# Second block's first norm: tiles 16 to 31 taken eight ticks later, 15 ticks placed between the first attention steps

### Which function is being tuned?

```python
# ... first block: linear attention and experts, x is its output ...
h = _layernorm(x, axis=-1) * (1 + ca) + sa          # modulated norm, 32 tiles of 128 rows
x = x + ga * _L1_attn_ref(h, w_qkvw, w_out)

def _L1_attn_ref(x, w_qkvw, w_out):                 # H = 16, G = 4, DIM = 256, HD = 4
    qkvw = x @ w_qkvw
    chunks = jnp.split(qkvw, G, axis=-1)
    subs = [jnp.split(t, G, axis=-1) for t in chunks]
    q, k, v, w = (jnp.concatenate([subs[i][j] for i in range(4)], axis=0) for j in range(4))
    ...                                             # 16 x 16 attention per row between "heads"
    attn = jax.nn.softmax(q @ k.swapaxes(-2, -1) * HD ** (-0.5), axis=-1)
    o = (attn @ v).swapaxes(1, 2).reshape(B, S, dim)
    return o * w.reshape(B, S, dim) @ w_out
# ... second norm, experts of the second block ...
```

### Which lines change?

The norm's stages from the normalising on, for tiles 16 to 31, come eight ticks later than before (`norm_at`); the moments of all tiles stay in their ticks. The norm thus has 50 ticks (0 to 49) where it had 42. The four turnings of chunk 0 stand in ticks 29 to 32, one in each, and the first products in ticks 33 and 34 (before: 37 and 38). Ticks 0 to 34 run ahead of the steps; the 15 ticks 35 to 49 are put between them: three ahead of step 0 and four behind each of steps 0, 1 and 2. Tiles from 21 on are transposed into `ps6` alone, since `ps7` then serves the steps, so each such transposition waits for the tile just before it to be read. The diff:

```diff
@@ -455,11 +455,27 @@
         OWv = OW.rearrange("(t p r) f -> t p (r f)", p=128, r=4)
 
         N_FIRST, N_SECOND, N_THIRD, N_FOURTH, N_FIFTH, N_PROJECT = 5, 6, 7, 8, 9, 13
-        N_TICKS = NT + N_FIFTH + 1
-
-        T_TURN, T_START = range(N_PROJECT + 17, N_PROJECT + 24, 2), NT + 6
-
-        N_HI = NT // 2
+        N_HI, N_SHIFT, N_RING = NT // 2, 8, 21
+        N_TICKS = NT + N_SHIFT + N_FIFTH + 1
+
+        T_TURN, T_START = range(N_PROJECT + 16, N_PROJECT + 20), N_PROJECT + 21
+
+        def norm_at(t, stage):
+
+            n = t - stage
+            if n >= N_HI:
+                n -= N_SHIFT
+                return n if N_HI <= n < NT else -1
+            return n
+
+        def turned_in(n):
+            return ps[6 + n % 2 if n < N_RING else 6]
+
+        def ticks_after(q):
+
+            first = T_START + 1
+            return {-1: range(first, first + 3), 0: range(first + 3, first + 7), 1: range(first + 7, first + 11),
+                    2: range(first + 11, N_TICKS)}.get(q, ())
         s["n_hp"] = s["silu"]
 
         def merge_tile(n):
@@ -1248,17 +1264,17 @@
                     for b in (2 * p, 2 * p + 1):
                         m = gate(1, 1, ps[p % 2][:, 256 * (b % 2):], b)
                     m.then_inc(s["gw_ps"], 1)
-                n = t - N_SECOND
+                n = norm_at(t, N_SECOND)
                 if 0 <= n < NT:
                     if n % 2:
                         pe.wait_ge(s["n_xa"], n // 2 + 1)
                     else:
                         pe.wait_ge(s["n_xn"], n // 2 + 1)
                     if n >= 2:
-                        by, k = vr_by(n - 2)
+                        by, k = vr_by(n - 2 if n < N_RING else n - 1)
                         pe.wait_ge(s[by], k)
                     for kk in range(2):
-                        m = e.transpose(ps[6 + n % 2][:, kk * 128:(kk + 1) * 128], xnr[n % 4][:, kk * 128:(kk + 1) * 128], ident[:, :])
+                        m = e.transpose(turned_in(n)[:, kk * 128:(kk + 1) * 128], xnr[n % 4][:, kk * 128:(kk + 1) * 128], ident[:, :])
                     m.then_inc(s["n_xT"], 1)
                 n = t - N_PROJECT
                 if 0 <= n < 16:
@@ -1331,7 +1347,7 @@
             pe.wait_ge(s["y"], M[0].NS)
             pe.wait_ge(s["su"], 4 * M[0].NG)
             pe.wait_ge(s["um"], 4 * M[0].NG)
-            for t in range(N_TICKS):
+            for t in range(T_START + 1):
                 merge_tick(t)
             def out_turn(n):
                 k = out_slot(n)[0]
@@ -1371,6 +1387,8 @@
                 mm(o, ident[:, :], X[:, out_tile(n), :], False, True).then_inc(s["pd_ps"], 1)
 
             scores(0)
+            for t in ticks_after(-1):
+                merge_tick(t)
             less_max(0)
             scores(1)
             for q in range(NQ):
@@ -1388,6 +1406,8 @@
                     out_project(n)
                 for n in out_at(q, O_TURN):
                     out_turn(n)
+                for t in ticks_after(q):
+                    merge_tick(t)
                 if q == NQ - 1:
                     pe.wait_ge(s["e_sb"], NQ - 1)
                     scale_rows(1, 0)
@@ -1963,7 +1983,7 @@
 
 
             def merge_tick(t):
-                n = t - N_THIRD
+                n = norm_at(t, N_THIRD)
                 if 0 <= n < NT and n % 2 == 0:
                     b = merge_tile(n) // 4
                     dve.wait_ge(s["n_xT"], n + 1)
@@ -1971,14 +1991,14 @@
                     if n >= 4:
                         dve.wait_ge(s["n_lo"], n - 3)
                     for kk in range(2):
-                        e.tensor_scalar(vr1[n % 4][:, kk, :], ps[6 + n % 2][:, kk * 128:(kk + 1) * 128], modT[:, 1, 2 + kk, b:b + 1],
+                        e.tensor_scalar(vr1[n % 4][:, kk, :], turned_in(n)[:, kk * 128:(kk + 1) * 128], modT[:, 1, 2 + kk, b:b + 1],
                                         modT[:, 1, kk, b:b + 1], ALU.mult, ALU.add).then_inc(s["n_vd"], 1)
                 n = t - 2
                 if 0 <= n < NT and n % 4 == 3:
                     g = n // 4
                     factor(16 + g, four(rstd[:, :], g))
                     minus_mean(16 + g, four(stat[:, :, 0], g), four(rstd[:, :], g), four(nmr[:, :], g))
-                n = t - N_FIRST
+                n = norm_at(t, N_FIRST)
                 if 0 <= n < NT and n % 2 == 0:
                     dve.wait_ge(s["rs_v"], 16 + n // 4 + 1)
                     if n >= 4:
@@ -2375,9 +2399,9 @@
                     if n >= 4:
                         act.wait_ge(s["n_lo"], n - 3)
                     for kk in range(2):
-                        e.activation(vr1[n % 4][:, kk, :], ps[6 + n % 2][:, kk * 128:(kk + 1) * 128], ACT.Identity,
+                        e.activation(vr1[n % 4][:, kk, :], turned_in(n)[:, kk * 128:(kk + 1) * 128], ACT.Identity,
                                      bias=modT[:, 1, kk, b:b + 1], scale=modT[:, 1, 2 + kk, b:b + 1]).then_inc(s["n_v"], 1)
-                n = t - N_FIRST
+                n = norm_at(t, N_FIRST)
                 if 0 <= n < NT and n % 2:
                     i = merge_tile(n)
                     act.wait_ge(s["nmr"], 8 + n // 4 + 1)
@@ -2434,7 +2458,7 @@
                 if q >= 2:
                     act.wait_ge(s["vm"], vm_n[q - 2])
                 elif q == 1:
-                    act.wait_ge(s["n_v"], NT)
+                    act.wait_ge(s["n_v"], N_RING - 1)
                 e.activation(ps[EB[q % 2]][:, :], ps[2 + q % 3][:, :], ACT.Exp, scale=0.5).then_inc(s["e_ps"], 1)
 
             def powers_beside(q):
@@ -2768,14 +2796,14 @@
 
 
             def merge_tick(t):
-                n = t - N_FOURTH
+                n = norm_at(t, N_FOURTH)
                 if N_HI <= n < NT:
                     by, k = vr_by(n)
                     pool.wait_ge(s[by], k)
                     e.tensor_copy(place1(HF[n // 16][0], n), vr1[n % 4].rearrange("p k (h t) -> p k h t", h=4)).then_inc(s["n_hp"], 1)
                 if t == T_START:
                     products(1)
-                n = t - N_FIFTH
+                n = norm_at(t, N_FIFTH)
                 if 0 <= n < NT:
                     if n < N_HI:
                         pool.wait_ge(s["n_hi"], n + 1)
```

### What does the profiler show before the change?

How to read it: one execution, slowest core, us unless ns; L and a number is a source line. 1 busy time by engine, 2 the same in 40 slices (tenths; PEclk the granted TensorE clock), 3 DMA queues, 4 the chain that set the end, 5 groups by cost and what they waited for, 6 DMA issues and landing times.

```text
span 1739.1 us, 38135 instructions
## 1 busy us (share of the span) xinstructions
PE 1523.6 (88%) x13596; PEld 1141.6 (66%) x13596; DVE 1170.0 (67%) x1825; ACT 891.8 (51%) x2193; POOL 1227.7 (71%) x1024
## 2 busy tenths in 40 slices
PE   6699999986999999999999967777787767699998
PEld 5455666565788888888888843333333226599997
DVE  7678898987454554544555557999999999533332
ACT  6768878753343443443444355545445436354553
POOL 4647777733376676676788637999999996466664
PEclk9899999996799999999999977989999978599999
DMA  6013444318245445444465470011111245388885
GB/s 219 17 34 114 147 129 145 120 40 319 85 98 121 122 100 123 121 98 121 110 183 158 101 225 7 1 31 31 40 31 43 91 152 194 140 266 258 257 253 153
DMA packets 148048, 217.34 MB, mean 125 GB/s; under 512 B 48904, under 2 KB 108576, under 8 KB 142752
## 3 DMA queue, kind: packets, MB, share of 16 engines
q1 hardware_dynamic: 115296, 132.26, 23.7%
q0 software_dynamic: 32576, 82.63, 19.3%
HBM read 143.23 MB, written 71.61 MB: 124 GB/s over the span
## 4 chain that ended last, share of the span: by engine, by line
PE 57%; POOL 20%; DVE 8%; issue 5%; DMA 4%; ACT 1%; POOLq 0%; DVEq 0%; ACTq 0%; SPq 0%
PE ps L826 54%; POOL BIG L2522 16%; DVE BIG L1416 4%; DMA BIG<-HB,BIG 4%; PE ps L943 1%; DVE BIG L2029 1%; PE ps L1124 1%; POOL BIG L2707 1%; POOL BIG L2706 1%; ACT BIG L2077 1%; POOL out L2696 1%; DVE bnst L1423 1%; POOL XD L2696 1%; POOL BIG L2684 0%; PE ps L1193 0%
## 5 line engine op out<-in xcount | busy, mean ns | idle before, releaser
L826 PE MATMUL ps<-BIG 128*128 128x256 f16 (+9 forms) x11168 | 1229.4, 285 | 130.1 <-DVE BIG L2007 55.3
L826 PEld LDWEIGHTS ps<-BIG 128*128 128x128 f16 (+3 forms) x11168 | 938.8, 100 | 389.7 <-DVE BIG L2007 81.8
L2522 POOL TENSOR_TENSOR BIG<-BIG 128x256 f16<-128x256 f32 (+6 forms) x550 | 735.1, 1389 | 212.9 <-ACT BIG L2077 200.8
L1416 DVE TENSOR_TENSOR BIG<-BIG 128x512 f16<-128x512 f32 (+12 forms) x345 | 302.2, 884 | 208.2 <-ACT BIG L2077 203.3
L2077 ACT ACTIVATE BIG<-BIG 128x512 f16<-128x512 f32 (+3 forms) x527 | 318.1, 661 | 227.2 <-DVE BIG L1416 199.4
L2077 ACT ACTIVATE BIG<-ps 128x64 f32<-128x64 f32 (+7 forms) x663 | 235.1, 424 | 209.5 <-PE ps L1124 116.1
L1416 DVE TENSOR_TENSOR BIG<-ps,BIG 128x512 f32<-128x512 f32 (+2 forms) x389 | 278.7, 784 | 13.6 <-PE ps L826 12.1
L2029 DVE TENSOR_REDUCE BIG<-BIG 128x160 f32<-128x2560 f32 x64 | 182.4, 2850 | 0.0
L1416 DVE TENSOR_TENSOR BIG<-BIG,ps 128x512 f32<-128x512 f32 (+2 forms) x149 | 95.7, 642 | 127.2 <-PE ps L826 126.8
L2696 POOL DMA_INDIRECT XD<-BIG x67 | 113.2, 1690 | 85.8 <-DVE BIG L1913 83.0
L2684 POOL DMA_INDIRECT BIG<-HB,BIG x106 | 114.6, 1081 | 50.6 <-issue 27.0
(11 more groups left out here) (167 smaller groups left out, 985.3 us busy)
## 6 DMA issues: line engine op xcount, KB each, us to landing
WD<-BIG SPq DMA_DIRECT2D x80, 256.0 KB
BIG<-in_v SPq DMA_DIRECT2D x32, 512.0 KB, 4.6
BIG<-in_w SPq DMA_DIRECT2D x24, 512.0 KB, 4.0
BIG<-WD SPq DMA_DIRECT2D x32, 384.0 KB, 7.8
HB<-BIG SPq DMA_DIRECT2D x64, 128.0 KB, 2.5
WG<-BIG SPq DMA_DIRECT2D x32, 256.0 KB
BIG<-WD SPq DMA_DIRECT2D x16, 512.0 KB, 5.1
XD<-X SPq DMA_DIRECT2D x32, 128.0 KB, 2.4
```

The source lines that it names most:

```text
L826: return e.matmul(o, lhsT, rhs, start=start, stop=stop, skip_group_check=True)
L1416: return e.tensor_tensor(o, a, b, op)
L2522: return e.tensor_tensor(o, a, b, op)
```

### How long did it take before?

| | |
|---|---|
| median of 3 runs | 1748.28 us (1744.76 to 1751.28) |
| profiled execution | 1740.87 us, span 1739.1 us |
| PE busy | 1523.6 us (88%) |
| POOL busy | 1227.7 us (71%) |
| DVE busy | 1170.0 us (67%) |
| ACT busy | 891.8 us (51%) |
| PE's share of the chain that ended last | 57% |
| POOL's share of that chain | 20% |

### What was expected?

The prediction took POOL, busy 348.1 of 352 us, to bound the steps: 14.7 us moved work less 4.7 earlier start less perhaps 3 idle gives about +7, so 1748.3 + 7 = 1755 us, range 1744 to 1766.

### Did it help?

New time over old: 1.0107, so slower.

The changed kernel takes 1766.03 us (median of 5 runs, 1763.35 to 1769.53), the kernel before 1747.98 us in the same comparison. The ratio is 1.0107 (the medians alone give 1.0103), with a 95% interval of 1.0092 to 1.0121: it is 18.05 us slower, and 1755 us was forecast.

The account below looks back on a forecast made before the run.

Parts of the forecast that it names:

- the first products come 4.7 us earlier: Ahead of the steps: turnings begin some 4 us earlier, about 2.8 us a tick; first products near 1064 instead of 1068.7 us.
- POOL's total work sets the price: Behind the start: twelve more tiles split there, 0.71 + 0.51 us each, put 14.7 us into POOL's nearly full stretch.
- 2.2 us of POOL's idle time: Fourth of four stretches counted as before the steps; POOL's idle time there was put at 21.7 us in all.
- some 3 us of idle time come off the price: Around the first steps: perhaps 3 us of POOL's idle time is subtracted from the 14.7 us of added work.
- the single bank and the lock-step: Tiles 21 to 31: one psum bank and four engines in lock-step each tick may add a little more; no size given.
- The way to the other side: In the steps: turnings, scores and first exponentials set the end, ticks fill idle time; 5 to 8 us kept, 1742 us.

### Why was the prediction wrong?

The forecast was 7 us slower; it is 18.05 us slower. The direction was right, the size and the mechanism were not.

**The main cause.** Behind the start of the attention steps stand 15 ticks of the norm. In eleven of them PE transposes a tile, DVE or ACT reads it, and PE may only then transpose the next. Every engine takes its program in order, so this chain doesn't run beside the steps but end to end with each step's own chain (maximum on DVE, then scores and the projections of chunk 1, the "heads", on PE, then the exponential on ACT). In the chain of waits these ticks stand with 17.6 us. From the first product to the end of the steps the kernel takes 401.1 us instead of 377.3, and all of it is lost by step 4: DVE's reduction that sums it stands 63.2 us behind the first product instead of 38.6. With all 15 ticks put ahead of step 0, out of the steps' way, the stretch from norm to end was 4.8 us shorter than in the changed kernel, and the time was 14.3 us above the kernel before instead of 18.05: taken together, the steps hid nothing of the ticks.

**That the first products come 4.7 us earlier: right.** It was 5.05 us (42.60 against 47.65 us from the first moments), and by the way that was forecast: the turnings begin 4.0 us earlier and stand 2.75 us apart, where 4 and 2.8 were expected.

**That POOL's total work sets the price, at 14.7 us moved behind the start: the step that failed.** POOL's work in the stretch did grow, by 11.0 us. But it was not what the time hung on: with POOL's subtraction taken away for 13 tiles, POOL had 5.7 us less to do, idled 6.0 us more, and the stretch from norm to end stayed at 444.2 us against 443.7. POOL does stand on the chain between the sums of steps 2 and 4, where 3.6 us are lost; my reading is that there it makes up what it had waited for. Without the subtractions that part took 13.2 us instead of 13.8, where the kernel before has 10.2. In the steady steps POOL is busy 99% of the time, and I took that share over to the first steps, where other waits end last. The forecast also counted 2.2 us of POOL's idle time as lying ahead of the steps that lie behind the first product (1068.70 to 1088.00 us); they are in no term of the sum. POOL's near-full state said what the later steps cost, not what the first three would bear.

**That some 3 us of idle time come off the price: wrong in sign, and the largest miss.** POOL's idle time from start to end rose from 10.67 to 23.33 us, by 12.7 us. My sum was 14.7 us of moved work less 4.7 of earlier start less 3 of idle time, 7.0 us. Against it the idle time makes 15.7 us more, the moved work 3.7 less and the earlier start 0.35 less: 7.0 + 15.7 - 3.7 - 0.35 = 18.7 us, the measured difference of the stretch. The balance of one engine adds up whatever the cause is. Only its idle term carries the mechanism, and that was the term that I guessed.

**That the single bank and the lock-step add only "a little": wrong by their size.** Between the steps of the changed kernel a tick with a transposition costs 1.3 to 1.4 us, 0.70 to 0.74 of reading and 0.42 of transposing with the handovers between. With three tiles moved to a second bank the stretch from norm to end became 2.8 us shorter; on the chain the ticks lost 5.6 us, 2.2 of them because DVE's normalising waited less beside POOL's products. The coupling of the engines is seen in the waits: DVE ran ahead of PE's heads before, summing step 0 at 15.1 us behind the start while PE was still busy with heads. Now its ticks need transpositions that PE has behind those heads, and DVE waits for transpositions 15.5 us in five waits, 10.1 of them in the two waits that fall behind heads (7.2 and 2.9). DVE's maximum for the next step stands behind these ticks, and so the delay goes round to PE.

**The way to the other side, that the ticks fill idle time: it had the right suspicion about the chain and the wrong conclusion.** The chain of the first steps does set the end rather than POOL's total, but the ticks lengthen that chain instead of filling its gaps.

Two smaller parts were seen but not isolated by a run. In two of the groups DVE's normalising of a tile takes about four times as long: 1.71 and 1.95 us instead of 0.40, on the chain, each time while POOL runs a product of 2.0 us. One of the two places:

```profile
1096.46 2.00 POOL L2550 TENSOR_TENSOR BIG<-BIG 128x1024 f32<-128x1024 f32 x1
...
1096.65 1.95 DVE L1461 TENSOR_SCALAR BIG<-X,stat,rstd 128x256 f32<-128x256 f32 x1
```

The Trainium skill ("SBUF — State Buffer", section "Who interferes with whom") says that a `tensor_scalar` can enter a two-port mode when its operands allow it, and that such an instruction of DVE and a GpSimd operation then exclude each other: the one that issues first holds the shared port pair for its whole length. The times agree with that: DVE starts 0.19 us behind POOL's product and ends 0.14 us behind it. The cost is about 1.3 + 1.55 = 2.9 us in this trace. With all ticks ahead of step 0, away from POOL's products, the same operation took 0.40 to 0.47 us each time. And TensorE runs more of the first steps at its lower level. Before the change PEclk is 0.50 from 1060 to 1082 us and 1.00 from 1084 to 1104; after it, it is 0.54 from 1060 to 1088 us, 1.00 from 1090 to 1096, 0.57 from 1096 to 1104 and 1.00 from 1104 to 1108. No run tried the clock alone, but its size can be bounded. The same 232 matmuls of heads, scores and turning behind the start add up to 36.8 us before and 40.9 after, 4.1 us more, and the eleven transposed tiles and the one before them take 6.4 us where 12 x 0.41 = 4.9 would do at the full level: as an estimate, at most some 5.6 of the 23.7 us.

### What carries over to other kernels?

Here a stage put between the steps of a loop was not hidden, because it had a chain of its own across the engines of the loop. Before interleaving, write down the chain of the inserted piece (here bank, read, bank: 1.35 us a tick) and the chain of the step, and where both pass through the same in-order engines add them, whatever the busy shares say. An engine's 99% in the steady state prices work put into the steady state; for work put into the ramp, read which wait ends last in the ramp. And an insertion can tie together two engines, one of which used to run ahead: look for waits that the inserted piece creates behind the other's long work.

### What was unexpected of the hardware?

The same transposition, two fp32 matmuls of 128 x 128, took 0.42 us in the changed kernel's second group of ticks and 0.66 us where all ticks stood in one row ahead of step 0 at PEclk 0.50, and the tick grew from about 1.35 to 1.61 us. TensorE had fallen to 1.2 GHz there before the ticks, during the turnings, and it stayed there through the ticks and into the first step, 40 us in all:

```profile
1060.00:1100.00 40.00, 24.18 (x90) 7.74 (x87) 21.24 (x37) 15.45 (x36) 28.56 (x36) 0.50 0.00 1
...
1104.00:1124.00 20.00, 15.72 (x127) 6.41 (x125) 17.74 (x16) 10.84 (x41) 20.00 (x13) 1.00 0.00 1
```

In the kernel before it fell during the turnings too (PEclk 0.50 from 1060 us), and it was back at 1.00 from 1084 us on.

Two halves of one bank would have been the plain way to double the room for transpositions. The Trainium skill ("PSUM — Partial Sum Buffer", section "PSUM bank collisions raise a hardware error") rules out that two engines touch one bank in the same partitions at once, even in different columns. No run here shows it.
